# Audio tower on one core: token sums, projection and second expert layer with tokens as the stationary operand

## The diff under test

`window_sum` (token sums), `project` and `layer2` now have the tokens as the stationary operand and the weights or inputs as the moving one, so that tokens come out on partitions. The transposes `h_rows`, `h2_rows` and `expert_rows` go, and the ScalarE steps `h2_rows` and `expert_out` with them. `layer1` treats one batch and two experts in a call instead of both batches and one expert. The expert biases are weighted and added on GpSimd (`add_biases`), the projection's bias sits in a spare row of `o_w`. Eight hidden buffers take the place of four. The two halves of the output channels of `inverses` and `window_spread` are one matmul. The set-up has a semaphore for each group of loads, part of the first pair's sums moves to VectorE, the set-up of the expert weights comes later, and the orders on all engines and the PSUM banks are new.

```diff
             def layer1(p, i):
+                b, ep = i // 4, i % 4
...
-                for c in range(2):
-                    at = slice(64 * c, 64 * c + 64)
-                    last = mm(banks_of(f"l1_{e}")[:, c, 0:PAIR], w1[at, e, :], tokens(n2st[at, p % 2]),
-                              start=True, stop=True)
+                for par in range(2):
+                    for c in range(2):
+                        at = slice(64 * c, 64 * c + 64)
+                        last = mm(banks_of(f"l1_{i}")[:, c, TOKENS * par:TOKENS * par + TOKENS], w1[at, 2 * ep + par, :],
+                                  n2st[at, p % 2, b, :, 0:HALF], start=True, stop=True)
...
-            def layer2(p, ep):
-                free(f"l2_{ep}", p)
-                for e in (2 * ep, 2 * ep + 1):
-                    until_drained(pe, f"l1_{e}", p)
-                for c in range(2):
-                    for par in range(2):
-                        e = 2 * ep + par
-                        last = mm(bank_of(f"l2_{ep}")[64 * par:64 * par + 64, 0:PAIR], w2[:, 2 * e + c, :],
-                                  hid[:, e % 4, c, :], start=(c == 0), stop=(c == 1))
-                last.then_inc(filled[f"l2_{ep}"], 1)
+            def layer2(p, k):
+                b, half = k // 2, k % 2
+                free(f"l2_{k}", p)
+                for ep in range(EP):
+                    until_drained(pe, f"l1_{EP * b + ep}", p)
+                for e in range(EXPERTS):
+                    at = e % 2 * TOKENS + half * HALF
+                    for c in range(2):
+                        last = mm(bank_of(f"l2_{k}")[0:HALF, C * e:C * e + C], hid[:, EP * b + e // 2, c, at:at + HALF],
+                                  w2[:, 2 * e + c, :], start=(c == 0), stop=(c == 1))
+                last.then_inc(filled[f"l2_{k}"], 1)
...
             def window_sum(p):
...
-                for lt in range(2):
-                    w0 = lt * (TOKENS - 128)
+                for half in range(2):
                     for b in range(2):
-                        last = mm(bank_of("agg")[64 * b:64 * b + 64, w0:w0 + 128], xin[:, p % 2, b, lt, :],
-                                  band[:, b, lt, :], start=(lt == 0), stop=(lt == 1), skip_group_check=True)
+                        at = C * (2 * half + b)
+                        wide = band[:, b, :, :].rearrange("p t w -> p (t w)")
+                        for lt in range(2):
+                            w0 = lt * TOKENS + half * HALF
+                            last = mm(row_bank("agg")[:, at:at + C], wide[:, w0:w0 + HALF], xin[:, p % 2, b, lt, :],
+                                      start=(lt == 0), stop=(lt == 1))
...
             def project(p):
...
-                for hp in range(HP):
+                for half in range(2):
                     for b in range(2):
-                        last = mm(bank_of("op")[64 * b:64 * b + 64, 0:TOKENS], o_w[:, hp, :],
-                                  utn[:, b, hp, :], start=(hp == 0), stop=(hp == HP - 1))
+                        at = C * (2 * half + b)
+                        for hp in range(HP):
+                            last = mm(row_bank("op")[:, at:at + C], utn[:, b, hp, half * HALF:half * HALF + HALF],
+                                      o_w[:, hp, :], start=(hp == 0), stop=(hp == HP - 1))
...
-            def h_rows(p):
...
-            def h2_rows(p):
...
-            def expert_rows(p, half):
...
             def inverses(p, b):
...
-                    for c in (slice(0, 64), slice(64, 128)):
-                        last = mm(banks_of(f"rb{b}")[c, hp // 2, TOKENS * (hp % 2):TOKENS * (hp % 2) + TOKENS],
-                                  pick[:, HP * b + hp, c], hi_half(rden[:, :]), start=True, stop=True)
+                    last = mm(banks_of(f"rb{b}")[:, hp // 2, TOKENS * (hp % 2):TOKENS * (hp % 2) + TOKENS],
+                              pick[:, HP * b + hp, :], hi_half(rden[:, :]), start=True, stop=True)
...
+            def add_biases(p):
...
+                every = [HALF, 4, EXPERTS, C]
+                link(nc.gpsimd.tensor_tensor(bias_of[:, :, :, :],
+                                             b2[:, :].rearrange("p (o e c) -> p o e c", o=1, e=EXPERTS).broadcast_to(every),
+                                             comb[:, p % 2].rearrange("p q (e o) -> p q e o", o=1).broadcast_to(every),
+                                             ALU.mult))
+                for width in (4, 2, 1):
+                    link(nc.gpsimd.tensor_tensor(bias_of[:, :, 0:width, :], bias_of[:, :, 0:width, :],
+                                                 bias_of[:, :, width:2 * width, :], ALU.add))
+                until_drained(pool, "op", p)
+                nc.gpsimd.tensor_tensor(h2b[:, p % 2], h2[:, p % 3], bias_of[:, :, 0, :], ALU.add).then_inc(bias_added, 1)
...
-            def expert_out(p, ep):
-                hold(act, late_loaded, 16 * LATE_LOADS)
-                until_filled(act, latest("yn0", "yn1"), p - 1)
-                until_filled(act, f"l2_{ep}", p)
-                nc.scalar.activation(yt[:, ep, :], bank_of(f"l2_{ep}")[:, 0:PAIR], ACT.Identity,
-                                     bias=b2[:, ep:ep + 1]).then_inc(drained[f"l2_{ep}"], 1)
...
-            def weigh(p, half):
+            def weigh(p, k):
+                b, half = k // 2, k % 2
...
-                until_filled(dve, f"yn{half}", p)
+                until_filled(dve, f"l2_{k}", p)
...
-            act.wait_ge(loaded, 16 * EARLY_LOADS)
+            act.wait_ge(tok_loaded, 32)
```

More of the change, by code:

```diff
@@ L45 @@
 TURNS = PAIRS + 6
-MAP_BANKS = [b for b in range(8) if b - BANK["kq"] not in (0, 1)][:5]
-PRODUCT_BANKS = [b for b in range(8) if b - BANK["kq"] not in (0, 1) and b - BANK["hn"] not in (0, 1)]
+KEPT = {BANK["kq"], BANK["kq"] + 1, BANK["agg"]}
+MAP_BANKS = [b for b in range(8) if b not in KEPT][:5]
+EXPERT_BANKS = list(dict.fromkeys(BANK[f"mx{i}"] + k for i in range(HP) for k in range(2)))[:3]
+PRODUCT_BANKS = MAP_BANKS[:4]
 def bank_users():
@@ L67, in bank_users @@
                 if p == 0 and step == "kq":
-                    use("maps", 0, MAP_BANKS)
-                if p == 0 and step == "hn":
-                    use("products", 0, PRODUCT_BANKS[:4])
+                    use("maps", 0, MAP_BANKS[:2])
+                if p == 0 and step == "agg":
+                    use("products", 0, PRODUCT_BANKS)
+                if p == 0 and step == "mt":
+                    use("experts", 0, EXPERT_BANKS)
     return before
@@ L182, in banks_of, with row_bank @@
             return psum[:, BANK[step]:BANK[step] + 2, :]
-        def token_rows(step):
-            return banks_of(step)[0:HALF, :, 0:2 * C].rearrange("p b (half c) -> p half b c", half=2)
+        def row_bank(step):
+            return bank_of(step)[0:HALF, 0:4 * C]
         def cst(name, rows=128):
@@ L241, in _ @@
         def _(sp):
[L242 to L245, removed]
+            sp.dma_start(kq_w[:, :, :].rearrange("p k u -> p (k u)"), io["W_kq"]).then_inc(kq_loaded, 16)
+            sp.dma_start(xt[:, 0, :], xt_v[0]).then_inc(xt_loaded[0], 16)
+            sp.dma_start(const[:, :], io["const"][:, 0:CONST_KEPT]).then_inc(const_loaded, 16)
             sp.wait_ge(zeroed, 1)
@@ L277, in store @@
             def store(p):
-                sp.wait_ge(out_ready, 2 * (p + 1))
+                for half in range(2):
+                    sp.wait_ge(out_ready[half], p + 1)
                 sp.dma_start(out_v[p], res[:, p % 2, :, :, :].rearrange("r b half c -> r (b half) c")
                              ).then_inc(out_stored[p % 2], 16)
+            set_up()
             for turn in range(TURNS):
-                stage(turn, 1, load_rows)
-                if turn == 1:
-                    set_up()
+                stage(turn, 0, load_columns)
                 stage(turn, 4, denominators)
-                stage(turn, 0, load_columns)
+                stage(turn, 2, load_rows)
                 stage(turn, 3, maxima)
@@ L300, in link @@
                 pool.wait_ge(y_summed, steps[0])
+            def add_biases(p):
+                for half in range(2):
+                    hold(pool, out_ready[half], p - 1)
+                hold(pool, late_loaded, 16 * LATE_LOADS)
+                hold(pool, comb_ready, p + 1)
+                every = [HALF, 4, EXPERTS, C]
[8 more added lines that the diff above has]
+                nc.gpsimd.tensor_tensor(h2b[:, p % 2], h2[:, p % 3], bias_of[:, :, 0, :], ALU.add).then_inc(bias_added, 1)
             def expert_sum(p, half):
+                hold(pool, bias_added, p + 1)
                 hold(pool, out_stored[p % 2], 16 * (p // 2))
-                until_drained(pool, f"yn{half}", p)
+                for b in range(2):
+                    until_drained(pool, f"l2_{2 * b + half}", p)
                 link(nc.gpsimd.tensor_tensor(yw[:, half, 0], yw[:, half, 0], yw[:, half, 1], ALU.add))
@@ L318, in query_plus_key @@
                 k = kq[:, 0, 0:PADDED + WIN].rearrange("p (a e) -> p a e", e=WIN)
```

(142 more changed lines are left out.)

221 lines of the change are left out of this document (100 added, 121 removed), and 17 rows, old and new, of the table PE_STEPS.

## What the kernel has to compute

```python
# 1. windows of 9 positions, additive attention inside each: 248 tokens remain
key = einsum('nwsc,cu->nwsu', x_win, W_key); qry = einsum('nwc,cu->nwu', x_ctr, W_qry)
weight = softmax(einsum('nwsu,u->nws', tanh(qry[:, :, None, :] + key + b), v), axis=2)
h = einsum('nwsc,nws->nwc', x_win, weight)                    # "token sums"
# 2. attention with 8 heads of 64 channels
n = layernorm(h); q, k, val = n @ WQ, n @ WK, n @ WV
A = softmax(einsum('bshc,bthc->bsth', q, k) / sqrt(8), axis=2)
h = h + einsum('bsth,bthc->bshc', A, val).reshape(B, S, 512) @ Wout + bout   # "projection"
# 3. mixture of 8 experts, 256 hidden units, the two best of each token weighted
n = layernorm(h); combine = softmax over the top 2 of (n @ Wg.T + bg)
for e in range(8):
    y = relu(n @ W1[e].T + b1[e]) @ W2[e].T + b2[e]           # first and second expert layer
    out = out + combine[..., e:e+1] * y
return h + out
```

## The kernel as it stood

| | before |
|---|---|
| median of the timed runs | 1,415.09 us |
| profiled execution, its time | 1,412.41 us |
| profiled execution, span | 1,410.5 us |
| granted TensorE clock, mean | 0.992 |
| PE busy | 1,340.2 us (95%) in 11,692 matmuls |
| PEld busy | 624.2 us (44%) in 11,692 loads |
| DVE busy | 1,068.5 us (76%) |
| ACT busy | 874.2 us (62%) |
| POOL busy | 426.4 us (30%) |

### One profiled run, no edit

How to read it: one execution, slowest core, us unless ns; L and a number is a source line. 1 busy time by engine, 2 the same in 40 slices (tenths; PEclk the granted TensorE clock), 3 DMA queues, 4 the chain that set the end, 5 groups by cost and what they waited for, 6 DMA issues and landing times.

```text
span 1410.5 us, 28982 instructions
## 1 busy us (share of the span) xinstructions
PE 1340.2 (95%) x11692; PEld 624.2 (44%) x11692; DVE 1068.5 (76%) x2425; ACT 874.2 (62%) x1185; POOL 426.4 (30%) x804
## 2 busy tenths in 40 slices
PE   4678999999999999999999999999999999999995
PEld 3434444444444444444444444444444444444432
DVE  3568777888777788877778887777888777787753
ACT  1256666667666666766666676666666666665653
POOL 3222233233323323332322333232233323221113
PEclk9899999999999999999999999999999999999999
DMA  3000000000000000000000000000000000000000
GB/s 85 9 13 10 5 9 13 13 14 13 6 13 9 13 13 13 14 6 10 12 14 13 13 14 6 9 13 14 13 14 13 6 8 14 13 5 6 6 5 8
DMA packets 41102, 17.67 MB, mean 13 GB/s; under 512 B 35206, under 2 KB 40454, under 8 KB 40904
## 3 DMA queue, kind: packets, MB, share of 16 engines
q1 hardware_dynamic: 40104, 14.74, 4.2%
q10 hardware_dynamic: 864, 1.07, 0.4%
HBM read 10.72 MB, written 4.06 MB: 10 GB/s over the span
## 4 chain that ended last, share of the span: by engine, by line
PE 70%; DVE 25%; ACT 2%; issue 1%; DMA 1%; ACTq 0%; POOL 0%; SPq 0%; POOLq 0%; DVEq 0%
DVE mx L586 15%; PE psum L824 14%; PE psum L873 13%; PE psum L814 12%; PE psum L884 8%; PE psum L906 4%; DVE sn L609 4%; PE psum L835 4%; PE psum L791 3%; PE psum L918 3%; PE psum L990 2%; PE psum L847 2%; PE psum L972 1%; PE psum L896 1%; PE psum L785 1%
## 5 line engine op out<-in xcount | busy, mean ns | idle before, releaser
L586 DVE TENSOR_REDUCE mx<-psum 128x4 f32<-128x992 f32 x256 | 294.7, 1180 | 67.8 <-PE psum L847 67.7
L322 POOL TENSOR_TENSOR tanh<-kq 128x28 f32<-128x28 f32 (+8 forms) x288 | 136.4, 473 | 600.6 <-PE psum L918 586.5
L354 ACT ACTIVATE prob<-psum 124x992 f32<-124x992 f32 x256 | 253.8, 1006 | 54.8 <-PE psum L824 53.9
L341 ACT ACTIVATE hid<-psum 128x992 f32<-128x992 f32 x256 | 248.2, 996 | 38.4 <-PE psum L814 36.6
L824 PE MATMUL psum<-g,nst 64*124 64x496 f32 x1024 | 260.4, 597 | 6.2 <-DMA g<-mneg 5.5
L814 PE MATMUL psum<-n2st,w 64*128 64x496 f32 x1024 | 259.4, 606 | 5.8 <-DVE mx L586 4.3
L873 PE MATMUL psum<-hid,w 128*64 128x496 f32 x1024 | 238.7, 588 | 2.3 <-ACT hid L341 2.1
L884 PE MATMUL psum<-prob,nn 124*64 124x496 f32 x1024 | 231.1, 582 | 0.8 <-ACT prob L354 0.8
L305 POOL TENSOR_TENSOR yw<-yw 124x512 f32<-124x512 f32 x64 | 86.4, 1350 | 364.6 <-DVE yw L575 364.6
L360 ACT ACTIVATE ut<-psum 128x496 f32<-128x496 f32 x128 | 74.8, 585 | 159.1 <-PE psum L884 158.4
L348 ACT ACTIVATE yt<-psum,b 128x496 f32<-128x496 f32 x128 | 85.6, 669 | 72.2 <-PE psum L873 72.2
(11 more groups left out here) (113 smaller groups left out, 1612.4 us busy)
## 6 DMA issues: line engine op xcount, KB each, us to landing
xt<-in_xT SPq DMA_DIRECT2D x32, 128.0 KB, 2.1
xin<-in_x SPq DMA_DIRECT2D x32, 128.0 KB, 3.3
out<-res SPq DMA_DIRECT2D x32, 124.0 KB
const<-in_const SPq DMA_DIRECT2D x1, 524.0 KB, 4.1
hid<-in_W1T ACTq DMA_DIRECT2D x1, 512.0 KB, 6.4
w<-in_W2T SPq DMA_DIRECT2D x1, 512.0 KB
g<-mneg SPq DMA_DIRECT2D x32, 15.5 KB
den<-ut SPq DMA_DIRECT2D x32, 15.5 KB
```

The costliest lines, as they stand in the source:

```text
L322: last = nc.gpsimd.tensor_tensor(t[:, :, 0:r + 1], q[:, :, 0:r + 1], k[:, 0:rows, r:r + 1].broadcast_to([128, rows, r + 1]), ALU.add)
L341: nc.scalar.activation(hid[:, e % 4, :, :], banks_of(f"l1_{e}")[:, :, 0:PAIR], ACT.Relu).then_inc(drained[f"l1_{e}"], 1)
L354: nc.scalar.activation(prob[0:HALF, i % 4, :].rearrange("p (k n) -> p k n", k=2), banks_of(f"s{i}")[0:HALF, :, 0:PAIR], ACT.Exp).then_inc( ...
L586: V.tensor_reduce(to[:, :, 2 * four:2 * four + 2, b], banks_of(f"mx{i}")[:, :, 0:PAIR].rearrange("p r (k s) -> p r k s", k=2), AX.X, ALU.m ...
```

## Expected

TensorE was taken to bound the steady stretch; +7.6 us per pair, 243 us over 32 pairs, less some 10 us possibly returned at the start, gave 1,650 us, range 1,570 to 1,740.

## Timing with the edit

The kernel now needs 21.3% more time.

The kernel became slower: 1,716.36 us (median of 4 runs, 1,714.91 to 1,718.36) against 1,414.9 us, a ratio of 1.2133 with a 95% interval of 1.2112 to 1.2154. The profiled execution has a span of 1,716.6 us, 306 us more than before.

A forecast was written before the change was run, and what follows sets the result against it.

The forecast's parts named there:

- token sums: TensorE step going from 8 instructions, 0.59 us, to 16, 1.65 us per pair of batches; forecast +1.1 us.
- projection: TensorE step going from 16 instructions, 1.66 us, to 32, 3.3 us per pair of batches; forecast +1.6 us.
- second layer: Second expert layer on TensorE, cut into 128 instructions per pair of batches; forecast 13.2 us instead of 6.64, +6.6.
- flips: The 40 TensorE transposes removed per pair of batches, 0.043 us each; forecast -1.7 us.
- The price of a matmul: New TensorE instructions cost 0.103 us each, set by an unhidden weight load; 64 moving columns alone would take 0.053 us.
- The sum of the steps: TensorE's added and removed work together: +7.6 us per pair of batches, 243 us over 32 pairs.
- The bias work on GpSimd and the removed ScalarE copies lie off the path: Claim that GpSimd's bias work and the dropped ScalarE copies do not affect the bounding TensorE path; no time assigned.
- The finer waits at the start may return some 10 us: At the kernel's start, finer waits may give back some 10 us, estimated from TensorE's idle time there.
- The rival of the prediction: Weight loads hide behind matmuls, 0.053 us per new instruction; three steps grow 0.5 us, kernel near 1,367 us; faster 0.11.

## Review

### Why the prediction was right about the direction and short of the size

**What cost the time.** The forecast was 1,650 us, between 1,570 and 1,740; the kernel took 1,716 us, against 1,415 before. The main cause is the weight loads of tokens taken as the stationary operand, in the second expert layer, the projection and the token sums. From a run with the sides of these three steps exchanged back and without the bias work on GpSimd, the time builds up again piece by piece: 1,373 us; with the token sums and projection as in the change 1,479 us (+106); with the second layer too 1,673 us (+194); with the bias work on GpSimd 1,716 us (+43). 300 of these 343 us are the three steps' new sides. The shares of the second layer and the bias work depend on the order, as told below. The first figure lies 41 us below the 1,414 us before; that run makes no flips, which cost 1.70 us a turn before, some 53 us, and has new waits and the new orders.

**Where the forecast fell short.** In the profiled executions the span grew by 306 us; the forecast had 233, which is 243 for the steps less 10 for the start. The steps grew by 260 us, new waits and small differences in the steady turns came to 39, the start grew by 0.5 where 10 were to come back, and the end by 7.

**The price of a matmul: right.** The prediction took an instruction of the set-up, 128 weight columns and 64 moving ones, corrected it for the slower pace at the start, and came to 0.103 us, twice what 64 moving columns need. The second layer showed 0.108 us. The correction had to come from instructions: the trace records a granted clock of 1.00 for that stretch, while eight matmuls that later took 1.66 us took 3.56 there. Two runs tell that the price is the load's: with 32 moving columns in place of 64 a call of 32 instructions took 3.43 us against 3.46 at full granted clock; with 64 weight columns in place of 124 it took 2.02 us, 0.063 us an instruction. The Trainium skill, page "TensorE: Matmul & The Clock Gate", section "LDWEIGHTS (loading the stationary operand)", says that a load lasts its number of columns divided by 1.2 in nanoseconds, whatever the number of rows. By that rule 124 columns make an estimate of 103 ns. In the trace a single load of 124 columns lasts 188 ns, but the loads overlap one another (4,096 of them would make 770 us one by one, and their engine is busy with them for 453); one follows the other every 108 ns, within 5% of the estimate.

**The sum of the steps: right in kind, a little low.** Second layer +6.6 us a turn forecast, +7.0 measured from start to start; projection +1.6 and +1.8; token sums +1.1 and +1.3; flips -1.7 and -1.7. Together +7.6 forecast, +8.4 measured: 260 us over the 31 turns from the first gate to the last, against the 243 us forecast for 32 pairs.

**"The bias work on GpSimd and the removed ScalarE copies lie off the path": wrong for the bias work.** It is not on TensorE's path by itself, but it slows a neighbour that is. In the trace a VectorE step of 72 elements with two inputs in SBUF takes 918 ns on average beside GpSimd's bias instructions, against 242 ns before, and in the turn read closely each such step ended 0.1 us after one of them. VectorE then reaches the weighting of the second layer late, and TensorE waits up to 1.1 us a turn for the PSUM banks. With the bias work left out the step took 231 ns, this wait was gone, and the kernel took 1,673 us: 43 us of the 301. The Trainium skill, page "SBUF — State Buffer", section "Who interferes with whom", says that a VectorE instruction with two SBUF inputs contends with a GpSimd instruction that reads SBUF, and that the pair of ports the two share is an exclusive lock. The trace agrees: 0.23 us of work became 1.32 us beside a GpSimd instruction of 1.27 us that had started just before it. The kernel before had such a step already: one of 72 elements took 1.82 us while four GpSimd instructions of the query and key sums followed each other closely. TensorE waited for only 0.24 us in that turn.

**"The finer waits at the start may return some 10 us": they did, and the first turns spent them.** TensorE's first eight gram matmuls (tokens times the attention's weights) start at 39.31 us; before, at 48.76. At the gate's first matmul, a step that comes once a turn, nothing is left of that: 138.35 us, against 137.89 before. Some 5 us go between the first gram matmuls and the first attention scores, where the set-up of the expert weights now lies (55.39 to 61.25 us; before it ran at 12 us). Most of the rest goes in turns at the lower of the clock's two levels, which the sum priced like the others: at a granted clock of 0.50 the token sums take 3.57 us (from 65.58), where they took 1.12 before (from 69.95, at 0.50 too).

```profile
39.31 3.68 PE L885 MATMUL psum<-nst,a_w 64*128 64x496 f32 x8 [0.69 <-ACT nst L393]
65.58 3.57 PE L955 MATMUL psum<-xin,band 128*124 128x64 f32 x16
138.35 0.60 PE L911 MATMUL psum<-g_w,n2st 64*124 64x8 f32 x8
```

Two runs bear this out, both without the bias work and with the second layer's old sides: the gate starts at 137.39 us with the new sides of the projection and the token sums, at 128.82 us with their old sides. So these two steps' new sides cost 8.6 us before the first gate. The end, which the sum left out, grew by 7 us.

**The rival of the prediction,** loads hidden behind matmuls and a kernel near 1,367 us, did not come: it would have needed 0.053 us an instruction. Loads and matmuls do overlap, but the load is the longer of the two here, and the matmul is what is hidden.

**Why one undo does not show this.** With the second layer's sides alone exchanged back the kernel took 1,633 us, 83 us less; with the bias work alone left out, 43 us less; with both, 237 us less. So beside the old sides the bias work is worth 154 us, and without it the second layer's new sides are worth 194. Either cause hides part of the other: with the sides alone exchanged back, TensorE's waits for VectorE grew from 1.6 to 4.3 us a turn, and its other steps took about 1.9 us longer at a lower granted clock.

### What to carry to other kernels

When the sides of a matmul are exchanged to save a transpose, count the weight columns to be loaded as well as the moving columns: here 128 loads of 124 columns for 64 moving ones cost 14.0 us, where 32 loads of 64 columns for 496 moving ones, two side by side, cost 7.0 us, and the flips saved were worth 1.7 us. Work put on GpSimd is off the path only if the VectorE steps with two SBUF inputs beside it are. And when undoing one part gives back less than its price, look for the wait that took its place and undo the two together.

### What was not expected of the hardware

With 32 instead of 64 moving columns in the second layer, less work for TensorE, the kernel went from 1,716 to 1,914 us. The instructions at full clock cost the same, but the clock fell: over stretches of 80 us the granted clock lay between 0.80 and 0.89, where the change as made held 1.00 in the steady stretch above, and two calls of the second layer, 7.0 us at full clock (one takes 3.43 us to the next start and 3.60 to its own end), took 8.21 us. Within these two calls the clock went from 1.00 (682 to 684 us) to 0.50, the lower of its two levels (686 to 688 us). What TensorE did before it fell there was a row of weight loads with very short matmuls between them, without a pause. This is one run of that kernel, and no run tells which of its stretches set the clock off. The page's row of the clock, in tenths, of that run:

```profile
PEclk9788898888888888889888889888888988888875
```

With half the weight columns, or with the second layer's old sides and the bias work kept, TensorE waited 3 us a turn for VectorE, and the granted clock was 0.94 to 1.00 in the same stretches; so these two times, from one run each, hold a loss by the clock as well: TensorE's steps other than the second layer took about 1.1 and 1.9 us a turn longer than after the change.
